# Edge-type pairs instead of destination blocks in TensorE's column groups of a gated graph network

**Profiler page.** One profiled execution on the slowest core, in us unless ns is written; L12 is line 12 of the kernel. 1 busy time (PEld: TensorE's weight loads), 2 busy tenths in 40 slices (PEclk: granted clock), 3 DMA queues, 4 the chain that ended last, 5 costly groups with the idle time before them and its releaser, 6 DMA issues. The chain is left out here.

```text
span 14286.6 us, 236380 instructions
## 1 busy us (share of the span) xinstructions
PE 10483.5 (73%) x63003; PEld 5164.6 (36%) x63003; DVE 7629.2 (53%) x21225; ACT 4725.5 (33%) x8560; POOL 6483.2 (45%) x8415
## 2 busy tenths in 40 slices
PE   3466666666577777777789998888888999767663
PEld 2322222222222222222264445545655666511122
DVE  6955555555577777777747775000100145499941
ACT  2222222222277777777730001000100100077700
POOL 0045545555566666666628885774376000000002
PEclk9955555555588989998889999999999999866786
DMA  2000000000144444444429997888688799633392
GB/s 54 0 3 0 0 0 0 0 0 0 39 160 159 158 159 159 159 159 159 159 99 387 387 390 259 305 294 302 213 301 292 262 376 412 275 154 153 126 398 112
DMA packets 933767, 2508.64 MB, mean 176 GB/s; under 512 B 251366, under 2 KB 748416, under 8 KB 824745
## 3 DMA queue, kind: packets, MB, share of 16 engines
q1 hardware_dynamic: 661034, 2096.56, 39.1%
q0 software_dynamic: 272192, 404.52, 8.7%
HBM read 1712.99 MB, written 794.56 MB: 176 GB/s over the span
## 5 line engine op out<-in xcount | busy, mean ns | idle before, releaser
L1330 PE MATMUL ps_all<-C,H 128*64 128x512 f16 x28812 | 3514.4, 386 | 262.3 <-issue 248.1
L800 POOL DMA_DIRECT2D cnt_d<-R x3984 | 2228.9, 560 | 1080.6 <-ACT R L759 605.7
L759 ACT ACTIVATE R<-ps_all 128x512 f16<-128x512 f32 x3984 | 2365.8, 597 | 973.3 <-DMA cnt_d<-R 703.8
L1330 PEld LDWEIGHTS ps_all<-C,H 128*64 128x64 bf16 x28812 | 1942.3, 111 | 1720.2 <-issue 602.3
L685 POOL DMA_INDIRECT rec_d<-payS,posS x1568 | 1580.5, 1008 | 2093.9 <-issue 1499.3
L983 POOL DMA_INDIRECT srt_d<-row,plS x1568 | 1938.4, 1236 | 496.7 <-issue 464.0
L781 PE MATMUL ps_all<-R,Dw 128*128 128x512 f16 x3984 | 1487.4, 426 | 792.3 <-ACT R L759 775.0
L777 PE MATMUL ps_all<-Kw,Sw 128*128 128x512 f16 x3984 | 1185.8, 426 | 121.9 <-DVE Kw L743 57.9
L590 ACT ACTIVATE pre<-ps_all 49x177 f16<-49x177 f32 x1372 | 432.9, 316 | 2310.3 <-PE ps_all L540 1164.7
L738 DVE TENSOR_TENSOR Sw<-ioH,slT 128x512 f16<-128x512 f16 x996 | 688.5, 691 | 943.0 <-PE ps_all L781 934.8
L540 PE MATMUL ps_all<-M,S 128*49 128x177 bf16 x1372 | 473.9, 345 | 977.7 <-ACT pre L590 702.1
(11 more groups left out here) (425 smaller groups left out, 15129.1 us busy)
## 6 DMA issues: line engine op xcount, KB each, us to landing
C<-cnt_d SPq DMA_DIRECT2D x1408, 896.0 KB, 11.4
C<-csum_d SPq DMA_DIRECT2D x98, 3136.0 KB, 16.7
cnt_d<-R SPq DMA_DIRECT2D x3984, 64.0 KB, 1.8
cnt_d<-R POOLq DMA_DIRECT2D x3984, 64.0 KB, 1.8
csum_d<-cs SPq DMA_DIRECT2D x168, 896.0 KB
seg_d<-res POOLq DMA_DIRECT2D x32, 1568.0 KB, 12.4
slab<-srt_d POOLq DMA_DIRECT2D x32, 808.5 KB, 18.1
rec_d<-payS,posS POOLq DMA_INDIRECT x1568
```

What stands on the lines that cost most here:

```text
L759: act.activation(R[q][u][:, :], ps[q][u % 2], ACT.Copy).then_inc(s_ev[q], 1)
L800: eng.dma_start(cnt_d[half][bass.ds(to[q][u], HP, step=QP), :], R[q][u][half:P:2, :]).then_inc(done[q * 4 + u], 16)
L1330: mm = pe.matmul(acc[u % 2][d * D:(d + 1) * D, :], Hc[:, s, m * D:(m + 1) * D], C[b][:, k, d, :], start=s == 0 and m == 0, stop=s == NB - ...
```

**Old kernel.**

- time, median of 3 runs: 14250.25 us (14247.85 to 14282.22)
- profiled execution, its own time: 14288.36 us
- span of the profiled execution: 14286.6 us
- TensorE, VectorE, ScalarE, GpSimd busy: 10483.5, 7629.2, 4725.5, 6483.2 us
- TensorE, the matmul of counts (L1330): 28812 instructions, 3514.4 us busy
- GpSimd, the scattering DMA of the sort (L983): 1568 instructions, 1938.4 us busy
- overflow turns of steps 0 to 3, first and last start: 7229.3 to 11474.1 us, in four separate stretches
- counts of steps 0 to 3: 7493.2 to 12391.2 us

**Task.**

```python
def step(feat, _):
    transformed = jnp.einsum('nd,khd->knh', feat, W) + b[:, None, :]     # W: 4 edge types, 64 x 64
    msgs = transformed[etypes, src]
    a = jax.ops.segment_sum(msgs, dst, num_segments=num_nodes)
    feat = _gru_cell(a, feat, w_ih, w_hh, b_ih, b_hh)
    return (feat, None)
feat, _ = jax.lax.scan(step, h, None, length=4)
...
seg_sum = jax.ops.segment_sum(edge_attr, row, num_segments=N)            # last layer, row = src
seg_max = jax.ops.segment_max(edge_attr, row, num_segments=N)
```

**Patch.** Both halves of TensorE's columns now work on one destination block at a time: one half takes the edge types 0 and 1, the other 2 and 3, each with 256 columns, and for two blocks the right side is a view of two stretches of 256 columns. The accumulator so has two types in its 128 partitions, and a message product takes 256 columns of it with the unpadded weights `Wt`, once for each type of a pair. `BK` and the counts of step 0 follow. The staging to `HX` leaves GpSimd for ScalarE in step 0 and for VectorE in steps 1 to 3. The 49 rounds of sorting are divided 17, 16, 16 over steps 0 to 2, where they were 17, 17, 15.

```diff
             AGH = sb(l0, "AGH", [P, NP])
-            Wz = sb(l0, "Wz", [P, 2, KT, D])
-            BK = sb(l0, "BK", [P, 2, KT, D])
+            Wt = sb(l0, "Wt", [P, 2, D])
+            BK = sb(l0, "BK", [P, 2, D])
             Wg = sb(l0, "Wg", [P, 4 * D])
...
                     for t in range(4):
-                        sp.dma_start(BK[32 * t:32 * t + 1, t // 2, :, :],
-                                     b0.rearrange("(a k) h -> a k h", a=1)).then_inc(s_ld, 16)
+                        sp.dma_start(BK[32 * t:32 * t + 1, :, :],
+                                     b0[t // 2 * 2:t // 2 * 2 + 2, :].rearrange("(a k) h -> a k h", a=1)).then_inc(s_ld, 16)
 
                 @block.tensor
...
@@ -1103,7 +1102,7 @@
                     dve.tensor_copy(Wg[:, :].rearrange("p (k m) -> p k m", k=2), psw[:, 0:2, :])
                     for u in range(2):
                         rows = slice(u * D, (u + 1) * D)
-                        dve.tensor_copy(Wz[rows, u, :, :].rearrange("p (a k) m -> p a (k m)", a=2), psw[rows, 2:4, :])
+                        dve.tensor_copy(Wt[rows, :, :].rearrange("p k m -> p (k m)"), psw[rows, 2 + u, :])
                     dve.tensor_copy(gb[D:2 * D, :], psb[D:2 * D, 0:4])
...
@@ -1114,7 +1113,7 @@
 
             def gnn_step(st):
                 first, final = st == 0, st == STEPS - 1
-                lots = {0: (0, 17, None), 1: (17, 34, (0, 56)), 2: (34, 49, (56, XN))}.get(st)
+                lots = {0: (0, 17, None), 1: (17, 33, (0, 56)), 2: (33, 49, (56, XN))}.get(st)
                 Hc, Hn = H3[st % 2], H3[(st + 1) % 2]
                 with Phase() as ph:
...
@@ -1160,6 +1159,19 @@
 
                         return 1 if isinstance(g, int) and g == LASTG else 2
 
+                    def staged(eng, kind, copy, y):
+
+                        if y >= XN // 2:
+                            return
+                        at = nc.values_load_multi_w_load_instructions(
+                            exT[0:1, 2 * y:2 * y + 2], engines=(kind,), min_val=0, max_val=(NB - 1) * 3 * D)[1]
+                        if y >= 2:
+                            eng.wait_ge(s_xm, y - 1)
+                            eng.sem_inc(s_tick, 1)
+                        for u in range(2):
+                            cp = copy(HX[y % 2][:, u, :], Hc[:, :, :].rearrange("p b f -> p (b f)")[:, bass.ds(at[u], 3 * D)])
+                        cp.then_inc(s_hx, 1)
+
                     def chunk(i, u, ch):
 
                         k = u * CH + ch
@@ -1251,19 +1263,6 @@
 
                     @block.gpsimd
                     def _(pool):
-                        for y in range(XN // 2):
-                            k = y % 2
-                            if k == 0:
-                                at = nc.values_load_multi_w_load_instructions(
-                                    exT[0:1, 2 * y:2 * y + 4], engines=(mybir.EngineType.Pool,), min_val=0,
-                                    max_val=(NB - 1) * 3 * D)[1]
-                            if y >= 2:
-                                pool.wait_ge(s_xm, y - 1)
-                                pool.sem_inc(s_tick, 1)
-                            for u in range(2):
-                                cp = pool.tensor_copy(HX[k][:, u, :],
-                                                      Hc[:, :, :].rearrange("p b f -> p (b f)")[:, bass.ds(at[k * 2 + u], 3 * D)])
-                            cp.then_inc(s_hx, 1)
                         if rest_of:
                             rest_of.pool(pool)
...
@@ -1280,13 +1279,17 @@
                             if y >= 2:
                                 pe.wait_ge(s_xa, y - 1)
                             c = C[e % 4][:, j, :, :]
-                            for m in range(3):
-                                for u in range(2):
-                                    mm = pe.matmul(acc[k][u * D:(u + 1) * D, :], HX[k][:, u, m * D:(m + 1) * D], c[:, u, :],
-                                                   start=m == 0, stop=m == 2)
+                            for u in range(2):
+                                for m in range(3):
+                                    for th in range(2):
+                                        mm = pe.matmul(acc[k][th * D:(th + 1) * D, u * 256:(u + 1) * 256],
+                                                       HX[k][:, u, m * D:(m + 1) * D], c[:, u, th * 256:(th + 1) * 256],
+                                                       start=m == 0, stop=m == 2)
                             if first:
                                 for u in range(2):
-                                    mm = pe.matmul(psC[k][u * D:u * D + 32, :], onesB[:, :], c[:, u, :], start=True, stop=True)
+                                    for th in range(2):
+                                        mm = pe.matmul(psC[k][th * D:th * D + 32, u * 256:(u + 1) * 256], onesB[:, :],
+                                                       c[:, u, th * 256:(th + 1) * 256], start=True, stop=True)
                             mm.then_inc(s_xm, 1)
 
                         def xmsgs(y):
@@ -1294,14 +1297,11 @@
                             pe.wait_ge(s_xa, y + 1)
                             if y >= 2:
                                 pe.wait_ge(s_xd, y - 1)
-                            for u in range(2):
-                                for q in range(KT):
-                                    mm = pe.matmul(psX[k][0:D, u * P:(u + 1) * P], Wz[:, u, q, :], AXs[k][:, q * P:(q + 1) * P],
-                                                   start=q == 0, stop=q == KT - 1)
-                                if first:
-                                    for q in range(KT):
-                                        mm = pe.matmul(psX[k][0:D, 256 + u * P:256 + (u + 1) * P], BK[:, u, q, :],
-                                                       CX[k][:, q * P:(q + 1) * P], start=q == 0, stop=q == KT - 1)
+                            for part, w, x in ((0, Wt, AXs[k]), (256, BK, CX[k] if first else None)):
+                                for t in range(2 if x is not None else 0):
+                                    mm = pe.matmul(psX[k][0:D, part:part + 256].rearrange("p (u n) -> p u n", u=2), w[:, t, :],
+                                                   x[:, :].rearrange("p (u t n) -> p u t n", u=2, t=2)[:, :, t, :], start=t == 0,
+                                                   stop=t == 1)
                             mm.then_inc(s_xt, 1)
                         counted(0)
...
+                                                  onesB[:, :], C[b][:, k, 0:nu, th * 256:(th + 1) * 256], start=s < 2,
                                                   stop=s >= NB - 2)
                             for k in range(CH):
                                 s = ch * CH + k
                                 for m in range(3):
-                                    for d in range(nu):
-                                        mm = pe.matmul(acc[u % 2][d * D:(d + 1) * D, :], Hc[:, s, m * D:(m + 1) * D],
-                                                       C[b][:, k, d, :], start=s == 0 and m == 0, stop=s == NB - 1 and m == 2)
+                                    for th in range(2):
+                                        to = acc[u % 2][th * D:(th + 1) * D, 0:nu * 256]
+                                        mm = pe.matmul(to.rearrange("p (d n) -> p d n", d=nu), Hc[:, s, m * D:(m + 1) * D],
+                                                       C[b][:, k, 0:nu, th * 256:(th + 1) * 256], start=s == 0 and m == 0,
+                                                       stop=s == NB - 1 and m == 2)
                             mm.then_inc(s_us[b], 1)
 
...
-                                    for q in range(KT):
-                                        mm = pe.matmul(psA[0:D, 256 + d * P:256 + (d + 1) * P], BK[:, d, q, :],
-                                                       CX[u % 2][:, q * P:(q + 1) * P], start=q == 0, stop=q == KT - 1)
+                            nu = pairs(g)
+                            for part, w, x in ((0, Wt, AXs[u % 2]), (256, BK, CX[u % 2] if first else None)):
+                                for t in range(2 if x is not None else 0):
+                                    to = psA[0:D, part:part + nu * P].rearrange("p (d n) -> p d n", d=nu)
+                                    mm = pe.matmul(to, w[:, t, :], x[:, :].rearrange("p (d t n) -> p d t n", d=2, t=2)[:, 0:nu, t, :],
+                                                   start=t == 0, stop=t == 1)
                             mm.then_inc(s_T, 1)
 
...
@@ -1391,8 +1392,12 @@
 
                     @block.scalar
                     def _(act):
+                        def copied(to, at):
+                            return act.activation(to, at, ACT.Copy)
                         if first:
                             act.wait_ge(s_bz, 1)
+                            for y in range(2):
+                                staged(act, mybir.EngineType.Activation, copied, y)
```

(26 more changed lines are left out.)

**Outcome.** The edit hardly moved the run time (+0.48%).

The changed kernel takes 14334.27 us, median of 9 runs (14310.08 to 14352.78), against 14266.06 us of 10 runs of the kernel before on the same chip: ratio 1.0048, 95% interval 1.0038 to 1.0059. It is slower by 68 us, where 346 us less were forecast. The profiled execution took 14305.65 us, with a span of 14304.2 us.

What follows compares the result with a forecast made beforehand. TensorE was taken to bound the overflow turns; savings of 84 + 100 + 15 + 60 + 60 + 20 = 339 us off 14,250 gave 13,911 us, stated as 13,920, range 13,780 to 14,060 us.

Steps and rivals of the forecast that it cites:

- the staging on VectorE at 0.3 us a turn: Overflow turns, steps 1 to 3: copies go to VectorE beside its additions, so 1.8 us a turn, not 1.5; saves 100 us.
- the way to the slower side: Overflow turns: register loads and copies on ScalarE and VectorE lengthen them, early sorting disturbs loads; about 14,320 us, slower 0.02.
- its early start: Main parts: about 140 us of sorting leaves each of steps 1 and 2, saving 30 us each; step 0 perhaps 20.
- The product's saving: TensorE message products: four 256-column instructions replace 16 of 128, saving 0.9 us per overflow turn and block pair, twice in step 0.
- ScalarE as the limit: Step 0 overflow turns: fall from 4.6 to perhaps 3.1 us, held by ScalarE's counts, sums and two staging copies; saves 84 us.
- The 1.5 us that the prediction gave TensorE alone: Overflow turns, steps 1 to 3: 2.4 us less 0.9 us of products; 1.8 us expected instead because of VectorE's copies.
- The term for the last, single block: Main parts: the last block uses both column groups, halving its matmuls' time, about 15 us a step, 60 in all.
- The faster messages of the last step: Main parts: of 25 x 0.9 us, nearly nothing comes through in the first three steps, about 15 us in the last.

**Why the prediction was wrong.**

The forecast was 13,920 us: the overflow turns were to fall from 4.6 to 3.1 us in step 0 and from 2.4 to 1.8 us in steps 1 to 3, 184 us in all, and the main parts by 155 us. Measured were 14334.27 us against 14266.06 before.

**The main cause** is the move of the staging off GpSimd: put back alone, with the new columns and the new division of sorting kept, the kernel ran at 0.9901 of the time before, where the full change ran at 1.0048 (each on its own chip). The stretches inside the steps sum to 5131 us with the full change and 4988 with the staging back. The overflow turns lengthened from 672 to 942 us instead of shortening, and with the staging back they took 569 us. The move did this in two ways, either of which is enough to hold a turn of steps 1 and 2 at 3.5 us.

- **Register loads in a serial engine.** VectorE now reads two places into registers for the copies and two for the additions in every turn. In step 3, where nothing is sorted, its series is 0.33 + 1.05 + 0.70 + 1.48 = 3.56 us and TensorE waits for it. With the copies from fixed places, and no place read for them, the 1.48 became 0.26 and the turn 2.27 us. So reading the two places cost 1.22 us, 56 x 1.22 = 68 us a step. The prediction put the staging on VectorE at 0.3 us a turn, taking 1.8 us for 1.5, and had no term for reading the places: that step failed. It named such loads as the way to the slower side, at 14,320 us, and gave that 2%. The loads for the additions had been there before, within the 1.69 us a turn that VectorE waited for TensorE. The Trainium skill, page "Runtime: NRT & Kernel Launch", section "Instruction fetch mechanics", puts a register load from HBM at about 200 ns. No run here shows one from HBM; the load of two places from on-chip memory took VectorE 0.53 us (median), and with the register instructions behind it 1.22 us.
- **Sorting beside the overflow turns.** The prediction counted its early start as pure gain. Holding it until the turns were over took step 0 from 5.61 to 3.80 us a turn, and with fixed places took steps 1 and 2 from 3.52 and 3.69 to 2.25 and 2.26 us. With the staging alone moved in the kernel before, step 0's turns went to 9.29 us although 4.7 us is their time without sorting, and the kernel to 1.0342 of its time. TensorE has spells there in which its instructions come only once in 0.73 us, with nothing in the profile releasing them, where five matmuls took 0.89 us together eight microseconds before. In the spell looked at, the granted clock was 1.00 and each matmul took its usual 0.38 us; the clock fell to 0.57 only after it. So the clock did not make this spell. A lower clock adds to the loss (it was 0.76 of full speed over 150 us of such turns, with fixed places), by how much is not shown.

**The product's saving** was sized rightly on TensorE: in the turns of one step 896 message instructions became 224, and the four of a turn take 1.03 us where 4 x 0.26 = 1.04 was forecast. But it did not come through whole. With the staging on GpSimd turns fell from 2.43 to 2.09 us and from 4.71 to 3.87, not to 1.8 and 3.1; that is 104 us of the 184. What held them was most likely VectorE again, with the loads for its additions alone: 0.70 + 1.37 us is the turn of 2.09 us, and 3.79 us its series in step 0, where the prediction had ScalarE as the limit. This was read from the trace and not tested. The 1.5 us that the prediction gave TensorE alone was not reached in any kernel.

**The main parts** gave 245 us, not 155. The term for the last, single block, which now uses both column groups, was right: 60 us forecast, 56 measured. The faster messages of the last step were put at 15 us and its other 24 groups gave 3. The rest, 186 us in steps 0 to 2, stands against 30 + 30 + 20 = 80 us forecast for sorting that starts and so ends earlier. Between kernels on the same chip, holding the sorting until the turns were over made the main parts 135 us longer on one chip and 167 on another. So the early start was worth about twice the forecast there. In the changed kernel it cost the turns 136 us (942 against 807 with the sorting held), about as much as it gave. With the copies from fixed places, where it was the only limit, it cost them 276 us (870 against 594).

Together: turns 454 us worse than forecast (942 against 672 - 184 = 488), main parts 90 us better, which makes 364 us of the miss of 414. Of the 454, 374 went away with the staging back on GpSimd. The remaining 50 us are in no stretch: the timed medians differ by 51 us more than the two profiled executions do, and that is not explained.

**Open:** by what route the sorting holds TensorE back. A fixed rate of instructions was tried with four nearly empty products a turn and does not fit (+0.2 to +0.3 us instead of +0.9, compared across two chips). The mean share of the DMA engines is 0.29 in such a stretch, and 0.07 and 0.24 within a spell, so plain bandwidth is not it. Sorting without its scattering DMAs was not tried.

**What to carry to other kernels.**

Before an engine takes over small work with places read at run time, add up its series in one turn, register loads included, and compare it with the turn that the faster engine will ask for: what fits into a 1.7 us wait comes out when the wait goes. An engine that is released early does not run for free; look for what it runs beside, not only for what it no longer runs beside. Test both alone and together, since two limits of the same height hide each other: each taken away alone left the turns of steps 1 and 2 at 3.5 us or more, both together brought them to 2.3 us.

**What the runs showed of the hardware.**

- Reading two runtime places into registers took about 1.0 to 1.2 us on VectorE: 1.22 us by taking it away, 0.96 to 1.06 us by the idle time before the additions. The load itself, one instruction for both places, took 0.53 us (median).
- While GpSimd sorted with its scattering DMAs, TensorE had spells with one weight load and one matmul in about 0.73 us, at a granted clock of 1.00. Over longer stretches the same stream ran 7.0 matmuls per us without sorting and 4.2 with it, at a DMA share of only 0.29 and a granted clock of 0.76.
- Two blocks as one right side of two separate stretches of 256 columns ran as fast as one stretch of 512: the median matmul of counts is 379 ns in the records of both kernels.
